# DLRM tower on one core: which engine builds the one-hot tiles, and how the table chunks are split

### Which function is being tuned?

```python
e = jnp.stack([tbl_0[ids[:, 0]], ..., tbl_26[ids[:, 26]]], axis=1)      # (512, 27, 128)
interactions = jnp.einsum('bfd,bgd->bfg', e, e)                         # (512, 27, 27)
x = interactions.reshape(B, F * F)[:, TRIL_IDX]                         # 351 pairs
z = jnp.concatenate([bottom_mlp_out, x], axis=1)
h = jnp.concatenate([z, r_bottom_mlp_out], axis=1)                      # (512, 607)
h = jnp.maximum(h @ W_top1 + b_top1, 0.0)                               # 512
h = jnp.maximum(h @ W_top2 + b_top2, 0.0)                               # 256
y = h @ W_top3                                                          # (512, 1)
```

### What does the change do?

All one-hot tiles are made by VectorE (`ONE_BY_ACT` is empty), 52 in place of 45; ScalarE's `onehots` is gone. Chunks 2 to 11 are subtracted in two halves, with the chunk's first one-hot tile between them, while `lo_ready` still counts whole chunks. Chunk 0 is loaded, cast and subtracted in halves, and TensorE's `look_up(0)` begins when the first half is there.

```diff
--- before.py
+++ after.py
@@ -60,7 +60,7 @@
 C_ROW, C_MINUS, C_ONE = {8: 0, 10: 8}, {8: 18, 10: 26}, 36
 C_B1, C_B2, C_W3, C_ALL = 37, 37 + M1, 37 + M1 + M2, 37 + M1 + 2 * M2
 
-ONE_BY_ACT = [(6, 7)] + [(k - 1,) for k in KT[1:]]
+ONE_BY_ACT = [()] * NH
 
 
 def pair_rows():
@@ -133,6 +133,9 @@
         ident_loaded = sem("ident_loaded")
         hot_ids_loaded = [sem(f"hot_ids_loaded{h}") for h in range(NH)]
         raw_loaded = [sem(f"raw_loaded{k}") for k in range(RAW)]
+        first_raw_loaded = sem("first_raw_loaded")
+        first_hi_ready = sem("first_hi_ready")
+        first_lo_ready = sem("first_lo_ready")
         bottom_loaded = sem("bottom_loaded")
         w_bot_loaded = sem("w_bot_loaded")
         w_pairs_loaded = sem("w_pairs_loaded")
@@ -215,6 +218,11 @@
 
         @block.sync
         def _(sp):
+            def load_first_chunk():
+                n = chunk_cols(0) // 2
+                sp.dma_start(raw[:, 0, 0:n], hot_in[0][0][:, 0:n]).then_inc(first_raw_loaded, 16)
+                sp.dma_start(raw[:, 0, n:2 * n], hot_in[0][0][:, n:]).then_inc(raw_loaded[0], 16)
+
             def load_chunk(c):
                 if c >= RAW:
                     sp.wait_ge(lo_ready, c - RAW + 1)
@@ -226,7 +234,7 @@
                              hot_ids_in[:, a * B:(a + n) * B]).then_inc(hot_ids_loaded[h], 16)
 
             sp.dma_start(ids[:, :], ids_in).then_inc(ids_loaded, 16)
-            load_chunk(0)
+            load_first_chunk()
             load_chunk(1)
             load_chunk(2)
             load_hot_ids(1)
@@ -272,11 +280,16 @@
 
             def look_up(c):
                 h = c // 2
-                pe.wait_ge(lo_ready, c + 1)
+                if c == 0:
+                    pe.wait_ge(first_lo_ready, 1)
+                else:
+                    pe.wait_ge(lo_ready, c + 1)
                 if c % 2 == 0 and h >= 2:
                     pe.wait_ge(found_taken, h - 1)
                 for k in range(KC[h]):
                     kt = c % 2 * KC[h] + k
+                    if c == 0 and k == KC[0] // 2:
+                        pe.wait_ge(lo_ready, 1)
                     if kt in ONE_BY_ACT[h]:
                         pe.wait_ge(onehot_by_act, act_onehots(KT_AT[h] + kt + 1))
                     else:
@@ -447,14 +460,25 @@
 
         @block.vector
         def _(dve):
-            def split(c):
-                dve.wait_ge(hi_ready, c + 1)
-                if c >= HILO:
-                    h = (c - HILO) // 2
-                    dve.wait_ge(looked_up, KT_AT[h] + ((c - HILO) % 2 + 1) * KC[h])
-                n = chunk_cols(c)
-                dve.tensor_tensor(lo[:, c % HILO, 0:n], raw[:, c % RAW, 0:n], hi[:, c % HILO, 0:n],
-                                  ALU.subtract).then_inc(lo_ready, 1)
+            def split_first(half):
+                n = chunk_cols(0) // 2
+                dve.wait_ge(hi_ready if half else first_hi_ready, 1)
+                dve.tensor_tensor(lo[:, 0, half * n:(half + 1) * n], raw[:, 0, half * n:(half + 1) * n],
+                                  hi[:, 0, half * n:(half + 1) * n],
+                                  ALU.subtract).then_inc(lo_ready if half else first_lo_ready, 1)
+
+            def split(c, first=0, end=2):
+
+                if first == 0:
+                    dve.wait_ge(hi_ready, c + 1)
+                    if c >= HILO:
+                        h = (c - HILO) // 2
+                        dve.wait_ge(looked_up, KT_AT[h] + ((c - HILO) % 2 + 1) * KC[h])
+                n = chunk_cols(c) // 2
+                last = dve.tensor_tensor(lo[:, c % HILO, first * n:end * n], raw[:, c % RAW, first * n:end * n],
+                                         hi[:, c % HILO, first * n:end * n], ALU.subtract)
+                if end == 2:
+                    last.then_inc(lo_ready, 1)
 
             def onehots(c, first=0, end=None):
                 h = c // 2
@@ -507,12 +531,18 @@
             dve.memset(pairs[:, :, :, :], 0.0).then_inc(pairs_zeroed, 1)
             dve.memset(embed[:, :, S:], 0.0).then_inc(slots_zeroed, 1)
             dve.wait_ge(consts_loaded, 16)
-            onehots(0, 0, 2)
-            split(0)
+            onehots(0, 0, 1)
+            split_first(0)
+            onehots(0, 1, 2)
+            split_first(1)
             onehots(0, 2)
-            for c in range(1, NC):
-                split(c)
-                onehots(c)
+            split(1)
+            onehots(1)
+            for c in range(2, NC):
+                split(c, 0, 1)
+                onehots(c, 0, 1)
+                split(c, 1, 2)
+                onehots(c, 1)
                 if c == 9:
                     dve.wait_ge(w_bot_loaded, 16)
                     dve.tensor_tensor(w_bottom, w_bot[:, 0, :], w_bot[:, 1, :], ALU.add).then_inc(w_bottom_ready, 1)
@@ -562,6 +592,13 @@
                 n = chunk_cols(c)
                 act.copy(hi[:, c % HILO, 0:n], raw[:, c % RAW, 0:n]).then_inc(hi_ready, 1)
 
+            def take_first_hi():
+                n = chunk_cols(0) // 2
+                act.wait_ge(first_raw_loaded, 16)
+                act.copy(hi[:, 0, 0:n], raw[:, 0, 0:n]).then_inc(first_hi_ready, 1)
+                act.wait_ge(raw_loaded[0], 16)
+                act.copy(hi[:, 0, n:2 * n], raw[:, 0, n:2 * n]).then_inc(hi_ready, 1)
+
             def take_found(h):
                 _, first, second = HOT[h]
                 act.wait_ge(looked_up, KT_AT[h + 1])
@@ -583,23 +620,6 @@
                 act.wait_ge(quad_turned, i + 1 if i < LASTQ else i + 2)
                 copy_quad(act.copy, i, 0 if i < LASTQ else FG // 2, FG).then_inc(quad_by_act, 1)
 
-            def onehots(h):
-                a, n = HOT_AT[h], len(HOT[h][0])
-                act.wait_ge(hot_ids_loaded[h], 16)
-                for kt in ONE_BY_ACT[h]:
-                    u = KT_AT[h] + kt
-                    made = act_onehots(u)
-                    if made:
-                        act.wait_ge(onehot_by_act, made)
-                    row = C_MINUS[KT[h]] + kt
-                    act.activation(distance[:, 0:n, :], hot_ids[:, a:a + n, :], ACT.Square,
-                                   bias=consts[:, row:row + 1]).then_inc(distance_ready, 1)
-                    act.wait_ge(distance_ready, made + 1)
-                    if u >= ONE:
-                        act.wait_ge(looked_up, u - ONE + 1)
-                    act.activation(onehot[:, u % ONE, 0:n, :], distance[:, 0:n, :], ACT.Relu,
-                                   bias=consts[:, C_ONE:C_ONE + 1], scale=-1.0).then_inc(onehot_by_act, 1)
-
             def take_over(t, lanes):
                 if lanes[0] == 0:
                     act.wait_ge(gram_ready, t + 1)
@@ -634,35 +654,29 @@
             n = len(HOT[0][0])
             act.dma_start(consts[:, :], consts_in).then_inc(consts_loaded, 16)
             act.dma_start(hot_ids[:, 0:n, :].rearrange("p f s -> p (f s)"), hot_ids_in[:, 0:n * B]).then_inc(hot_ids_loaded[0], 16)
-            take_hi(0)
+            take_first_hi()
             take_hi(1)
             take_hi(2)
             act.wait_ge(consts_loaded, 16)
-            onehots(0)
             take_hi(3)
             take_hi(4)
             take_found(0)
-            onehots(1)
             take_hi(5)
             take_hi(6)
             take_found(1)
-            onehots(2)
             take_hi(7)
             take_hi(8)
             take_found(2)
             take_quad(0)
-            onehots(3)
             take_hi(9)
             take_quad(1)
             take_hi(10)
             take_found(3)
             take_quad(2)
-            onehots(4)
             take_hi(11)
             take_quad(3)
             take_found(4)
             take_quad(4)
-            onehots(5)
             take_quad(5)
             take_quad(6)
             take_last_found(0)
```

### Where does the old version spend its time?

One profiled execution on the slowest core, in us unless ns is written; L12 is line 12 of the kernel. 1 busy time (PEld: TensorE's weight loads), 2 busy tenths in 40 slices (PEclk: granted clock), 3 DMA queues, 4 the chain that ended last, 5 costly groups with the idle time before them and its releaser, 6 DMA issues.

```text
span 109.9 us, 2640 instructions
## 1 busy us (share of the span) xinstructions
PE 102.7 (93%) x1076; PEld 91.6 (83%) x1076; DVE 71.3 (65%) x150; ACT 65.0 (59%) x136; POOL 67.8 (62%) x68
## 2 busy tenths in 40 slices
PE   6997999999999999997999999799999998986992
PEld 6973888888888888996999899788999797975990
DVE  5399999999999999940069305970388132497120
ACT  4279696996997990793168407742385412488112
POOL 0777777787787787777767777677776760000000
PEclk9999999999999999999999999999999999999999
DMA  2999999989669931122111221222212220000000
GB/s 29 321 281 339 380 382 394 286 317 319 177 183 395 397 125 48 33 57 63 51 54 48 55 67 51 48 54 54 67 52 48 48 54 24 0 6 0 0 0 1
DMA packets 5661, 14.57 MB, mean 133 GB/s; under 512 B 1681, under 2 KB 1937, under 8 KB 5522
## 3 DMA queue, kind: packets, MB, share of 16 engines
q1 hardware_dynamic: 3314, 10.06, 25.9%
q0 software_dynamic: 2048, 4.20, 13.4%
q10 hardware_dynamic: 288, 0.15, 0.8%
HBM read 14.41 MB, written 0.00 MB: 131 GB/s over the span
## 4 chain that ended last, share of the span: by engine, by line
POOL 40%; PE 37%; issue 12%; DMA 4%; DVE 3%; ACT 2%
POOL rows L262 40%; PE mlp L362 11%; PE gram L334 11%; PE mlp L373 7%; PE mlp L342 4%; PE turned L318 3%; DMA rows<-in_cold,ids 2%; DVE pairs L212 2%; DMA ids<-in_ids 2%; PE mlp L384 1%; ACT pairs L212 1%; ACT h L628 1%; DVE h L500 1%; ACT distance L632 0%; ACT embed L203 0%
## 5 line engine op out<-in xcount | busy, mean ns | idle before, releaser
L262 POOL DMA_INDIRECT rows<-in_cold,ids x64 | 67.6, 1057 | 21.9 <-issue 19.2
L300 PE MATMUL gram<-onehot,hi 128*128 128x512 f32 (+1 forms) x96 | 35.4, 377 | 0.9 <-ACT onehot L600 0.8
L300 PE MATMUL gram<-onehot,lo 128*128 128x512 f32 (+1 forms) x96 | 34.5, 368 | 0.0
L212 DVE COPY pairs<-gram 30x128 f32<-30x128 f32 (+5 forms) x72 | 19.3, 268 | 21.0 <-PE gram L334 20.0
L472 DVE TENSOR_SCALAR onehot<-hot_ids,consts 128x1024 fp32r<-128x1024 int16 (+1 forms) x45 | 29.7, 717 | 1.7 <-DMA hot_ids<-in_hot_ids 1.7
L212 ACT COPY pairs<-gram 30x128 f32<-30x128 f32 (+5 forms) x72 | 17.8, 248 | 13.5 <-PE gram L334 12.6
L300 PEld LDWEIGHTS gram<-onehot,hi 128*128 128x128 f32 x96 | 18.1, 188 | 4.9 <-ACT onehot L600 1.6
L300 PEld LDWEIGHTS gram<-onehot,lo 128*128 128x128 f32 x96 | 18.1, 189 | 2.7
L563 ACT CAST hi<-raw 128x1024 fp32r<-128x1024 f32 (+2 forms) x12 | 12.6, 1048 | 6.5 <-DMA raw<-in_hot 3.9
L334 PEld LDWEIGHTS gram<-embed 128*64 128x64 f32 x512 | 15.3, 138 | 1.2 <-ACT embed L203 1.0
L334 PE MATMUL gram<-embed 128*64 128x60 f32 x512 | 15.8, 222 | 0.5 <-ACT embed L203 0.5
(11 more groups left out here) (27 smaller groups left out, 68.6 us busy)
## 6 DMA issues: line engine op xcount, KB each, us to landing
raw<-in_hot SPq DMA_DIRECT2D x6, 512.0 KB, 4.8
raw<-in_hot SPq DMA_DIRECT2D x4, 640.0 KB, 4.2
hot_ids<-in_hot_ids SPq DMA_DIRECT2D x5, 256.0 KB, 5.6
rows<-in_cold,ids POOLq DMA_INDIRECT x64, 2.8
w_pairs<-in_w_pairs SPq DMA_DIRECT2D x1, 1024.0 KB, 6.6
raw<-in_hot SPq DMA_DIRECT2D x2, 256.0 KB, 3.9
w_bot<-in_w_bot SPq DMA_DIRECT2D x1, 512.0 KB, 6.2
w<-in_w SPq DMA_DIRECT2D x1, 512.0 KB
```

Of the source, the lines that this page charges most:

```text
L212: last = copy(pairs[lane * QUAD:lane * QUAD + n, t % 2, :, q * QUAD + first:q * QUAD + end], own[:, q % 2 * S + col:q % 2 * S + col + JB, ...
L262: pool.indirect_dma_start(out=rows[:, t % 2, c, :], out_offset=None, in_=cold_in[c], in_offset=bass.IndirectOffsetOnAxis(ap=ids[:, t * len ...
L300: last = pe.matmul(found[:, f, :], part[:, c % HILO, at:at + D], onehot[:, (KT_AT[h] + kt) % ONE, f, s0:s1], start=(kt == 0 and part is hi ...
```

### How long did it take before?

| what | value |
|---|---|
| median of 3 runs | 112.05 us |
| the profiled execution | 111.65 us, span 109.9 us |
| TensorE (matmul) busy | 102.7 us, 93% |
| VectorE busy | 71.3 us, 65% |
| ScalarE busy | 65.0 us, 59% |
| GpSimd busy | 67.8 us, 62% |
| granted TensorE clock | 1.00 throughout |

### What was predicted before the run?

VectorE's look-up tiles and GpSimd's gathers were taken as the bounds; look-ups ending 3 us later, less about 0.9 and 0.6 us absorbed, left 1.5 us: 112.05 + 1.5 = 113.6 us, range 112.1 to 115.0 us.

### Faster or slower?

The edit cost 3.1% of the run time.

The changed kernel takes 115.05 us (median of 4 runs, 114.94 to 115.3) against 111.94 us before (median of 4 runs beside it): ratio 1.0314, interval 1.0279 to 1.0349. The plain quotient of the two medians is 1.028, at the low end of the interval. The kernel is slower by about 3%, above the predicted range. The profiled span is 113.3 us in place of 109.9, 3.4 us more.

A forecast was written before the change was run, and what follows sets the result against it.

The forecast's parts named there:

- VectorE's pace: In the look-ups: VectorE, without idle time until its last one-hot tile, decides TensorE's pace by chunk 3.
- Seven tiles cost VectorE 4.2 us: One-hot tiles on VectorE: two narrow ones of about 0.4 us and five of 0.68 us, together 4.2 us.
- Ten halved subtractions cost 0.9 us: VectorE's subtractions: each halving costs at most 0.17 us, about 0.09 us with overlap; ten give 0.9 us.
- The early start doesn't last: Start of the look-ups: TensorE starts some 0.7 us sooner, but VectorE's pace decides by chunk 3.
- VectorE's last tile is ready at about 52.9 us: End of VectorE's one-hot tiles: the last one moves from 47.8 to about 52.9 us.
- TensorE ends some 0.5 us behind VectorE: End of the look-ups: TensorE ends at 53.4 us, 3 us later than before, some 0.5 us behind VectorE.
- 0.9 us and 0.6 us of the delay are absorbed in two waits for gathers: After the look-ups: turn(7)'s gather wait hides about 0.9 us, the one ahead of grams(1) about 0.6 us.
- 3.0 - 1.5 = 1.5 us predicted: Whole span: TensorE's look-ups end 3 us later, gather waits absorb part, and 1.5 us is left without slack.
- Halved subtractions would hold gathers up less: GpSimd's gathers, strongest opposite case: halves delay them less and, if VectorE keeps its lead, the end is 111.0 us.

### Why was the prediction wrong?

The prediction was 113.6 us, slower by 1.5 us; measured were 115.05 us, slower by 3.1 us. The direction and the main mechanism, VectorE's pace, were right; two steps of the sum failed, and both made it too small: when VectorE is done with its last one-hot tile, and how much of the delay later waits absorb.

The main cause is VectorE's pace. With all 52 one-hot tiles on it, VectorE is what TensorE waits for at the end of the look-ups, and nothing behind that point gives much of the time back. In the last look-up of the changed kernel TensorE stands still for 0.51 us and then starts a new one-hot tile only every 0.66 us (51.30, 51.97, 52.63, 53.30, 53.95 us), which is VectorE's time for one tile; before, it went through without a wait. Four kernels had all tiles on VectorE, and in each the span ends 59.3 to 59.4 us behind its last tile:

| kernel | last tile ready | look-ups done, `turn(7)` starts | span | span less last tile |
|---|---|---|---|---|
| before (7 tiles on ScalarE) | 47.84 us | 50.45 us | 109.9 us | 62.1 us |
| all tiles on VectorE, nothing else | 52.43 | 53.07 | 111.8 | 59.4 |
| the change with chunk 0 loaded whole | 52.64 | 53.27 | 112.0 | 59.4 |
| the change with TensorE's stop filled | 53.69 | 54.33 | 113.0 | 59.3 |
| the change | 53.90 | 54.54 | 113.3 | 59.4 |

The measured times divide the loss. The kernel before ran at 111.77 us beside these runs. With the seven tiles on VectorE alone it took 113.57 us, 1.8 us more. Adding the halved casts and subtractions and the early start, with chunk 0 still loaded whole, gave 114.05 us, 0.5 us more, which is not clear of the noise. Adding the split load gave the change itself, 115.05 us, 1.0 us more. Giving only the five wide tiles back to ScalarE brought 115.05 down to 112.70 us.

Point by point:

- Seven tiles cost VectorE 4.2 us: near. With nothing else changed its last tile came 4.6 us later (52.43 against 47.84 us).
- Ten halved subtractions cost 0.9 us: somewhat less. In chunks 8 to 11, where the comparisons took the same time, a chunk took 0.07 us longer with halves (4.79 against 4.72 us for chunk 10), so ten cost some 0.7 us. In the profiled executions this is hidden by one-hot comparisons of 0.81 us in place of 0.74, which come in chunks 2 to 7 and not in each kernel: from chunk 2 on VectorE took 42.84 us with the tiles alone moved, 42.97 with the halves and chunk 0 loaded whole (no long comparison), and 43.64 in the change.
- The early start doesn't last: right. TensorE's look-ups began only 0.25 us sooner (6.21 against 6.46 us), and VectorE began chunk 2 later than before, not sooner (10.26 against 8.50 us).
- VectorE's last tile is ready at about 52.9 us: wrong, it was 53.90. This is the first step that failed. I took it that every chunk would still be there when VectorE came to it, and put the price of the split load at nothing. With chunk 0 in two transfers the cast of chunk 2 began at 9.17 us in place of 7.01, and VectorE stood still for 1.21 us. In the three kernels with a whole load that cast began at 7.0 to 8.0 us, in the five with a split load at 8.9 to 9.6 us, also in the kernel before with nothing but the load split (9.12 us). Loading chunk 0 whole in the changed kernel took the wait away, gave 1.0 us of time back and moved the last tile from 53.90 to 52.64 us. Of these 1.26 us the earlier start on chunk 2 explains 0.59; the rest is the longer comparisons, which no run ties to the load. The Trainium skill, "Perfetto Trace Analysis", DMA Optimizations, says that small DMAs below 2 KB have significant overhead per transfer, and that splitting may help where the DMA engines are generally idle. The runs agree on the outcome: chunk 0's rows went from 2 KB to 1 KB for each partition, and in the changed kernel the DMA engines were busy for 88% of the time from 2 to 9 us, as they were with the whole load. Whether the smaller rows or the additional transfer in the queue make chunk 2 late was not tried.
- TensorE ends some 0.5 us behind VectorE: right, 0.64 us.
- 0.9 us and 0.6 us of the delay are absorbed in two waits for gathers: this is the second step that failed. The look-ups ended 4.1 us later, the span 3.4 us later, so 0.7 us was absorbed, not 1.5. The first wait is the one of `turn(7)` in the kernel before, and the sum took all of it as slack. But `grams(0)` also waits for ScalarE's copy of the look-ups, and with the gather there in time it still begins 0.94 us behind the start of `turn(7)` (55.48 against 54.54 us); before it began 1.31 us behind (51.76 against 50.45). That leaves some 0.4 us. ScalarE's copy of `turn(7)` itself, which I had put ahead of `grams(0)`, is not waited for: it began at 51.87 us, after `grams(0)`. The wait ahead of `grams(1)` gave about 0.3 us.
- In the span the terms were thus 3.0 - 1.5 = 1.5 us predicted and 4.1 - 0.7 = 3.4 us measured.
- Halved subtractions would hold gathers up less: gathers came earlier, which was worth nothing. The last gather starts at 85.57 us in place of 88.98, and no turn waits for one. Most of this, to 86.60 us, came already with the tiles moved and whole subtractions.
- The slow clock looks like a cause of the loss and is not one. After TensorE's stop of 2.17 us the granted clock was 0.50 for some 3 us, and the matmuls took 0.63 us. This dip seemed worth 1.6 us: eight matmuls took 3.43 us (12.28 to 15.71) where eight at the upper level take 1.81. With the stop filled by matmuls on zeros the clock stayed at 1.00 and the time fell only to 114.67 us, since TensorE then waited for VectorE anyway. Two of the four runs of the change had a clock of 1.0 throughout and took 115.3 and 115.04 us, the two with the dip 115.06 and 114.94 us. The Trainium skill, "TensorE: Matmul & The Clock Gate", What's actually happening, has the clock fall to 1.2 GHz after idle time. The profiled execution agrees. Where VectorE is not what TensorE waits for, a dip does cost: with the seven tiles back on ScalarE two runs with a long dip (mean clock 0.97) took 115.9 us and four with a shorter one 114.35 to 114.81 us.

### What carries over to other kernels?

Before work is moved to an engine that has no idle time, compare when it finishes with when the consumer finishes: here VectorE's lead over TensorE was 2.6 us and the seven tiles alone cost it 4.6 us, so TensorE had to wait, and the engine relieved, ScalarE, was only 59% busy. A load that is split to start one step earlier can delay the loads queued behind it; look at when the next chunks land, not only at when the first does. A visible stop and a slow clock early in the trace count only if the consumer is still behind at the next wait for the producer.

### What did the runs show of the hardware?

A gather's issue by GpSimd took 1.0 us as a rule and up to 1.76 us when one of VectorE's whole subtractions had begun just before. Timeline of GpSimd before:

```profile
28.82 1.02 POOL L262 DMA_INDIRECT rows<-in_cold,ids  x1 [0.30 <-issue]
30.14 1.76 POOL L262 DMA_INDIRECT rows<-in_cold,ids  x1 [0.30 <-issue]
```

The subtraction beside the second began at 29.60 us and ended at 31.08 us. Whole subtractions don't do this each time. Before, eight gathers took 1.5 us or more; with all tiles on VectorE and whole subtractions three did (1.52, 1.75 and 1.76 us), and with the halves of the changed kernel the longest took 1.22 us. A subtraction is not the only thing beside which it happens: with the halves and chunk 0 loaded whole one gather took 1.59 us from 8.28 us on, while the next subtraction began at 9.67 us. The Trainium skill, "SBUF — State Buffer", Who interferes with whom, says that a VectorE instruction with two SBUF inputs contends with a GpSimd instruction that reads SBUF. The rows of the kernel before agree; no run here takes the subtractions away to test it.

After a stop of TensorE the clock did not always fall: the same changed kernel ran with the dip in two executions and without it in two, and with the five wide tiles back on ScalarE a stop of 1.66 us left it at 1.00.

The same comparison of 128x1024 elements took VectorE 0.74 us or 0.81 us. In the changed kernel the longer ones come behind the two halves of a subtraction in chunks 2 to 7, and in chunks 8 to 11 there are none; what makes them longer is open.

Chunk 2 lands 1 to 2 us later after one more transfer, while its own issue by SyncE moved only by about 0.5 us. These runs don't explain it; other row sizes were not tried.
